# Attention of a Perceiver layer: loops unrolled, the softmax sums divided anew among GpSimd, DMA and TensorE

### What is the reference?

```python
x = x + _L0_xattn_ref(_layernorm(x, axis=-1), ctx_1024, ctx_1024, ...)
...
q = query @ Wq + bq          # and k, v of the context; split into 16 heads of 32
scores = jnp.einsum('bhqd,bhkd->bhqk', q, k) / jnp.sqrt(HEAD_DIM)
attn = jax.nn.softmax(scores, axis=-1)
out = jnp.einsum('bhqk,bhkd->bhqd', attn, v)
```

### What was edited?

The loops over pairs of heads become plain Python loops, so that every head has its own instructions. Units have four PSUM banks, scores still three; the bank of the denominators is gone, and the last sums use a bank of the units, which ScalarE then copies into the head's GpSimd total. The value products come in seven bursts a head (six and the tail) where there were eleven. Five quads a head (D) are summed by DMAs which GpSimd issues: the first writes the quad to `dma_sum`, and the others add to it, each after the one before has landed. One quad is left for TensorE (P) and ten for GpSimd (B, nine additions). The values of a head have one buffer, loaded when the head before has finished its value products. The diff, cut to its core:

```diff
-BURSTS = {6: (0,), 12: (1,), 18: (2, 3), 24: (4,), 30: (5, 6), 36: (7,), 42: (8, 9), 48: (10,), 54: (11,), 60: (12, 13)}
-TAIL_AT, TAIL = 2, (14, 15)
-DEN_AT, TURN_AT = 24, 60
+BURSTS = {12: (0, 1), 21: (2, 3), 30: (4, 5, 6), 40: (7, 8), 49: (9, 10), 58: (11, 12, 13)}
+TAIL_AT, TAIL = 3, (14, 15)
+DEN_AT, TURN_AT = 21, 58
-BANKS = 3
+BANKS, UNIT_BANKS = 3, 4
-OWNER = "BBBBBBBPBBPPBPBP"
-LAST_OWNER = "BBBBBBPPBPPPBPPP"
+OWNER = "BBBBBDBDBBDBDBDP"
+LAST_OWNER = "BBBBBDBDPPDPPPPP"
...
-        vh = sb("vh", [P, 2, KT, HD])
+        vh = sb("vh", [P, KT, HD])
...
-        den_sb = sb("den_sb", [P, 2, S])
+        dma_sum = sb("dma_sum", [P, 4 * S])
...
+        def den_bank(h):
+
+            return pass1[UNIT_BANKS - 1] if h >= H - 2 else pass1[(DEN_AT + AHEAD) % UNIT_BANKS]
...
+            for h in range(H):
...
+                if h < H - 1:
                     sp.wait_ge(pv_done, QUADS * (h + 1))
-                    load_v(h + 2, u)
-                    store_den(h, u)
+                    load_v(h + 1)
+                store_den(h)
...
+            def denominators(h):
+                bank = den_bank(h)
+                pe.wait_ge(dma_added, dma_adds(h))
+                if h < H - 2:
+                    pe.wait_ge(part_done, PARTS * (h + 2) + DEN_AT + AHEAD + 1)
+                if h < H - 1:
+                    for q in quads_of(OWNER, "P"):
+                        for j in range(4):
+                            pe.matmul(bank[j * HD:(j + 1) * HD, :], ones[:, 0:HD], prob[:, (4 * q + j) % SLOTS, :],
+                                      start=True, stop=False)
                 for j in range(4):
-                    m = pe.matmul(den_ps[j * HD:(j + 1) * HD, :], ones[:, 0:HD], pool_sum[:, u, j * S:(j + 1) * S], start=False, stop=True)
+                    pe.matmul(bank[j * HD:(j + 1) * HD, :], ones[:, 0:HD], dma_sum[:, j * S:(j + 1) * S], start=False, stop=False)
+                pe.wait_ge(pool_added, pool_adds(h))
+                for j in range(4):
+                    m = pe.matmul(bank[j * HD:(j + 1) * HD, :], ones[:, 0:HD], pool_sum[:, h % 2, j * S:(j + 1) * S],
+                                  start=False, stop=True)
                 m.then_inc(den_done, 1)
...
+            def fold(h, q):
+
+                n = quads_of(owners(h), "D").index(q)
+                pool.wait_ge(exp_done, KT * h + 4 * q + 4)
+                if n == 0:
+                    if h:
+                        pool.wait_ge(den_done, h)
+                    pool.dma_start(dma_sum[:, :], four(q)).then_inc(dma_added, 16)
+                else:
+                    pool.wait_ge(dma_added, dma_adds(h, q) - 16)
+                    pool.dma_start(dma_sum[:, :], four(q), accum_op=ALU.add).then_inc(dma_added, 16)
...
+            def denominators_out(h):
                 act.wait_ge(den_done, h + 1)
-                act.activation(den_sb[:, u, :], den_ps[:, :], ACT.Copy).then_inc(den_evac, 1)
+                act.activation(pool_sum[:, h % 2, 0:S], den_bank(h)[:, :], ACT.Copy).then_inc(den_evac, 1)
...
+                    if k == TAIL_AT + 1 and h:
+                        values_out(h - 1)
+                    exponential(h, k)
+                    if k == DEN_AT and h:
+                        denominators_out(h - 1)
```

More of the change, by code:

```diff
@@ L464, in owners, with quads_of, pool_adds, dma_adds @@
 def owners(h):
[L466 to L479, removed]
+    return LAST_OWNER if h == H - 1 else OWNER
+def quads_of(own, who):
+    return [q for q in range(QUADS) if own[q] == who]
+def pool_adds(h, q=QUADS - 1):
+    return (len(quads_of(OWNER, "B")) - 1) * h + max(sum(k <= q for k in quads_of(owners(h), "B")) - 1, 1)
+def dma_adds(h, q=QUADS - 1):
+    return 16 * (len(quads_of(OWNER, "D")) * h + sum(k <= q for k in quads_of(owners(h), "D")))
 def attend(nc, scratch, ident, ones, stacks, maxima, o_part, den_d):
@@ L503, in attend, with score_bank, beside, four @@
         KS, KM = 3 * HD, 3 * HD + 1
-        vh = sb("vh", [P, 2, KT, HD])
+        vh = sb("vh", [P, KT, HD])
         prob = sb("prob", [P, SLOTS, S])
         pool_sum = sb("pool_sum", [P, 2, 4 * S])
-        den_sb = sb("den_sb", [P, 2, S])
+        dma_sum = sb("dma_sum", [P, 4 * S])
         score = [ps(f"score{j}", [P, 512]) for j in range(BANKS)]
-        pass1 = [ps(f"pass1{j}", [P, 512]) for j in range(BANKS)]
+        pass1 = [ps(f"pass1{j}", [P, 512]) for j in range(UNIT_BANKS)]
         out_ps = ps("out_ps", [P, 512])
-        den_ps = ps("den_ps", [P, 512])
         keys_in = [[sem(f"keys_in{u}{c}") for c in range(LOADS)] for u in range(2)]
-        q1_in, q2_in, v_in = ([sem(f"{n}_in{u}") for u in range(2)] for n in ("q1", "q2", "v"))
+        q1_in, q2_in = ([sem(f"{n}_in{u}") for u in range(2)] for n in ("q1", "q2"))
+        v_in = sem("v_in")
         score_ready, exp_done, pv_done = sem("score_ready"), sem("exp_done"), sem("pv_done")
-        pool_added = sem("pool_added")
-        den_fed, den_done, o_evac, den_evac, den_stored = sem("den_fed"), sem("den_done"), sem("o_evac"), sem("den_evac"), sem("den_stored")
+        pool_added, dma_added = sem("pool_added"), sem("dma_added")
+        den_fed, den_done, o_evac, den_evac, den_stored = sem("den_fed"), sem("den_done"), sem("o_evac"), sem("den_evac"), [sem("den_stored0"), sem("den_stored1")]
         block = ctx.enter_context(nc.Block())
+        def score_bank(h, k):
+            if h == H - 1 and k % (2 * BANKS) >= BANKS:
+                return pass1[k % BANKS]
+            return score[(KT * h + k) % BANKS]
+        def den_bank(h):
+            return pass1[UNIT_BANKS - 1] if h >= H - 2 else pass1[(DEN_AT + AHEAD) % UNIT_BANKS]
+        TURN_UNIT = (TURN_AT + AHEAD) % UNITS
+        turn_bank = pass1[TURN_UNIT % UNIT_BANKS]
+        def beside(h, k):
+            n = k + AHEAD
+            return h + 1 + n // UNITS, n % UNITS
+        def four(k):
+            return prob[:, (4 * k) % SLOTS:(4 * k) % SLOTS + 4, :].rearrange("p a n -> p (a n)")
         @block.sync
@@ L523, in rows @@
             def rows(h):
-                return bass.ds(h * HD, HD)
+                return slice(h * HD, (h + 1) * HD)
             def load_q(q, q_in, h, u):
@@ L534, in load_keys, with load_v, store_den @@
                                  src[rows(h), c * n:(c + 1) * n]).then_inc(keys_in[u][c], 16)
[L536 to L540, removed]
+            def load_v(h):
+                sp.dma_start(vh[:, :, :].rearrange("p k d -> p (k d)"),
+                             v_d[h].rearrange("p b n -> p (b n)")).then_inc(v_in, 16)
+            def store_den(h):
                 sp.wait_ge(den_evac, h + 1)
[L542 to L549, removed]
+                sp.dma_start(den_d[:, h, :], pool_sum[0:P:HD, h % 2, 0:S]).then_inc(den_stored[h % 2], 16)
+            load_v(0)
+            for h in range(H):
+                u = h % 2
+                if h < H - 2:
                     sp.wait_ge(p1_ready, UNITS * (h + 1))
@@ L555, in _ @@
                     load_q(q2, q2_in, h + 2, u)
+                if h < H - 1:
                     sp.wait_ge(pv_done, QUADS * (h + 1))
-                    load_v(h + 2, u)
-                    store_den(h, u)
[L559 to L585, removed]
+                    load_v(h + 1)
+                store_den(h)
+            for u in range(2):
+                sp.wait_ge(den_stored[u], 8 * H)
@@ L587, in _, with unit @@
         @block.tensor
         def _(pe):
-            def unit(i, u, h, base, n):
+            def unit(h, n):
                 c, t = n // C, n % C
+                u, i = h % 2, h // 2
                 per = UNITS // LOADS
-                if n % per == 0 and not first_pair(i):
+                if i and n % per == 0:
                     pe.wait_ge(keys_in[u][n // per], 48 * i)
-                if n == 0:
+                if i and n == 0:
                     pe.wait_ge(q1_in[u], 48 * i)
-                freed = n - free_at(u, n)
-                pe.wait_ge(part_done, base + freed - (freed <= 0))
-                if n == 5:
+                if n >= UNIT_BANKS:
+                    pe.wait_ge(part_done, PARTS * h + n - UNIT_BANKS + 1)
+                else:
+                    pe.wait_ge(part_done, PARTS * (h - 1) + UNITS + n - UNIT_BANKS + 1)
+                if n == TURN_UNIT + UNIT_BANKS:
@@ L600, in unit, with turn @@
                     pe.wait_ge(turn_copied, h)
-                pe.matmul(pass1[bank_of(u, n)][:, :], q1[0:KS, u, t * P:(t + 1) * P],
+                if h > 1 and n == DEN_AT + AHEAD + UNIT_BANKS:
+                    pe.wait_ge(den_evac, h - 1)
+                pe.matmul(pass1[n % UNIT_BANKS][:, :], q1[0:KS, u, t * P:(t + 1) * P],
                           keys[0:KS, u, c * 512:(c + 1) * 512], start=True, stop=True).then_inc(p1_ready, 1)
-            def turn(u, h, beside):
-                pe.wait_ge(part_done, PARTS * (h + 1) + (3 if beside else 0))
+            def turn(h):
+                pe.wait_ge(part_done, PARTS * (h + 1) + (TURN_UNIT + 1 if h < H - 1 else 0))
```

(210 more changed lines are left out.)

### Where does the old version spend its time?

The page is one execution under the profiler, slowest core; times in us unless marked ns, Lnnn a source line. Parts: engine busy times, 40 slices in busy tenths (PEclk is TensorE's granted clock), DMA queues, the critical chain, the costliest instruction groups (busy, mean ns, idle before and its releaser), DMA issues. The chain is left out here.

```text
span 1541.7 us, 24447 instructions
## 1 busy us (share of the span) xinstructions
PE 1479.2 (96%) x7820; PEld 920.2 (60%) x7820; DVE 867.9 (56%) x1355; ACT 720.2 (47%) x1292; POOL 815.3 (53%) x207
## 2 busy tenths in 40 slices
PE   7999999999999999999999999999999995989899
PEld 6678888888655555545545545555555432667677
DVE  5233443343577677667677676776776702446442
ACT  4222222222366666666666666665665674431310
POOL 5000000000197798779779779778877984321332
PEclk9999999999899999999999999999999998989999
DMA  8377667666423233243242332323314004120020
GB/s 263 97 237 216 187 194 225 188 186 206 152 62 100 74 78 96 68 110 76 62 111 67 91 82 67 99 73 88 96 55 120 1 1 141 55 82 2 28 82 28
DMA packets 90682, 163.68 MB, mean 106 GB/s; under 512 B 8625, under 2 KB 41649, under 8 KB 83186
## 3 DMA queue, kind: packets, MB, share of 16 engines
q1 hardware_dynamic: 90610, 162.86, 36.5%
HBM read 102.14 MB, written 53.61 MB: 101 GB/s over the span
## 5 line engine op out<-in xcount | busy, mean ns | idle before, releaser
L691 DVE TENSOR_REDUCE parts<-pass 128x1 f32<-128x512 f32 x952 | 586.8, 683 | 235.0 <-PE pass L601 234.4
L730 POOL TENSOR_TENSOR pool_sum<-prob,pool_sum 128x2048 f32<-128x2048 f32 x141 | 645.9, 4581 | 13.6 <-ACT prob L758 0.5
L758 ACT ACTIVATE prob<-score 128x512 f32<-128x512 f32 x992 | 512.2, 611 | 295.5 <-PE score L622 283.8
L622 PE MATMUL score<-q,keys 97*128 97x512 f32 x992 | 412.7, 418 | 2.5 <-ACT prob L758 1.4
L601 PE MATMUL pass<-keys,q 96*128 96x512 f32 x952 | 396.8, 417 | 1.5 <-DVE parts L691 0.2
L727 POOL TENSOR_TENSOR pool_sum<-prob 128x2048 f32<-128x2048 f32 x16 | 73.4, 4588 | 524.8 <-ACT prob L758 524.8
L622 PEld LDWEIGHTS score<-q,keys 97*128 97x128 f32 x992 | 189.0, 191 | 184.1 <-issue 114.9
L636 PE MATMUL out_ps<-prob,vh 128*32 128x512 f32 x2048 | 259.6, 602 | 3.2 <-ACT prob L758 3.1
L601 PEld LDWEIGHTS pass<-keys,q 96*128 96x128 f32 x952 | 180.8, 190 | 96.5 <-DVE parts L691 72.8
L250 ACT ACTIVATE khi<-proj,bk_sb 128x512 fp32r<-128x512 f32 x64 | 43.8, 690 | 223.4 <-PE proj L386 211.4
L940 POOL TENSOR_TENSOR w_low<-w_raw,w_high 128x2048 fp32r<-128x2048 f32 x13 | 59.6, 4586 | 113.5 <-ACT w_high L1136 113.5
(11 more groups left out here) (192 smaller groups left out, 1324.7 us busy)
## 6 DMA issues: line engine op xcount, KB each, us to landing
keys<-keys_high SPq DMA_DIRECT2D x112, 256.0 KB, 4.7
keys_high<-khi SPq DMA_DIRECT2D x16, 1024.0 KB, 4.4
keys_low<-klo SPq DMA_DIRECT2D x16, 1024.0 KB, 7.8
values<-o_part SPq DMA_DIRECT2D x16, 1024.0 KB, 9.1
vh<-values SPq DMA_DIRECT2D x16, 1024.0 KB, 5.3
o_part<-in_ctxT SPq DMA_DIRECT2D x15, 1024.0 KB, 11.1
keys<-keys_low SPq DMA_DIRECT2D x56, 256.0 KB, 4.2
w_raw<-in_experts SPq DMA_DIRECT2D x8, 1024.0 KB, 5.2
```

The costliest lines, as they stand in the source:

```text
L622: pe.matmul(score_bank(u, h, k)[:, :], keys[0:KM, u, k * P:(k + 1) * P], q2[0:KM, u, :], start=True, stop=True).then_inc(score_ready, 1)
L691: dve.tensor_reduce(parts[:, n % C, n // C:n // C + 1], pass1[bank_of(u, n)][:, :], AX.X, ALU.max).then_inc(part_done, 1)
L730: pool.tensor_tensor(pool_sum[:, u, :], four(q), pool_sum[:, u, :], ALU.add).then_inc(pool_added, 1)
L758: act.activation(prob[:, k % SLOTS, :], score_bank(u, h, k)[:, :], ACT.Exp, scale=1.0 / math.sqrt(HD)).then_inc(exp_done, 1)
```

### How fast was the old version?

| what | before |
|---|---|
| median of three runs | 1542.44 us (1539.99 to 1543.01) |
| the profiled execution | 1543.42 us, span 1541.7 us |
| TensorE busy | 1479.2 us, 96% |
| VectorE busy | 867.9 us, 56% |
| ScalarE busy | 720.2 us, 47% |
| GpSimd busy | 815.3 us, 53% |
| main DMA queue, share of 16 engines | 36.5% |

### What happened to the run time?

The kernel now needs 2.2% more time.

The changed kernel takes 1574.25 us (1570.95 to 1579.8), the kernel before 1541.22 in the same comparison: a ratio of 1.0225, with a 95% interval of 1.0203 to 1.0248. It is slower.

A forecast was written before the change was run, and what follows sets the result against it. TensorE was taken to bound the attention stage at 55.5 us a head; 40 us saved on sums and 19 us on bursts gave 1483 us unhindered, and about 30 us returned made 1513 us, range 1484 to 1565.

The forecast's parts named there:

- The saving on TensorE: Attention stage: three fewer quads of sums save 2.7 us a head, four fewer bursts 1.2 us; 1483 us if unhindered.
- The term for what the head gives back: Attention head: waits for values, copies, longer tile stretches and GpSimd's folds return 2 us a head, about 30 us.
- the wait for the values: TensorE after the tail burst: the single-buffered load lands 5.3 us after issue, so TensorE waits 1 to 3 us a head.
- nearly full: GpSimd in a 51 us head: 41 us of additions, five DMA issues and waits for folds of about 7 us.
- the longer stretches of tiles: Attention loop: these and ScalarE's copies directly behind bursts may cost half a microsecond more.
- a route to slower: GpSimd: 10 us folds, waits of about 5 us before three folds, over 58 us a head, near 1580 us; slower 0.24.

### Why was the prediction wrong?

The forecast was 1513 us with 1484 to 1565 as range; the measured 1574.25 is slower than the kernel before. The main cause is the four accumulating DMAs, or folds, of each head: with them left out, and their four quads missing from the denominators, the changed kernel took 1474.28 us, 100 us less.

They act in two ways that stand at nearly the same height, so that neither cure alone helps much. First, they fill the DMA engines beside the load of the values, which now has one buffer and little time. SyncE issues it 1.2 us after the tail burst instead of 0.13, because its issues before that take longer, and it lands after 7.8 us instead of 4.9. So TensorE waits 5.1 us a head (76.9 us in all) instead of 0.8, and runs on at 1.2 GHz for a stretch. Second, GpSimd issues them in order between its additions and before each waits for the one before: its own round takes 55.6 us in a head where nothing waits for the values, as long as a whole head before the change (55.5). Loading the values in two parts removes the first and brought only 19 us (1555.67); leaving out two of nine additions relieves the second and brought nothing (1575.89); both together brought 77 us (1497.47).

Point by point:

- The saving on TensorE, fewer quads of sums and fewer bursts, was forecast as 3.9 us a head. It is real and larger: with neither folds nor the wait for values, the head took 49.9 us against 55.5, 5.6 us less. Of the difference of 1.7 us, 0.9 is that a tile inside a stretch came every 0.487 us before and every 0.471 there (means over 13 heads, some 55 such tiles a head); why is not shown, and the rest was not broken down.
- The term for what the head gives back is the step that failed: "I count 2 us a head returned", mostly waits for the values and for folds. The mechanisms were the right ones, but the term was sized too small by a factor of four: the head came to 58.0 us against 49.9, so about 8 us were returned. Of these the wait for the values is 5.1 us, where 1 to 3 had been forecast. That forecast started from the 5.3 us that the load took in the kernel before, where no fold ran, and left some 2 us at most for a fold beside it; with the folds the load took 7.8 us and was issued about 1 us late.
- The lower clock behind a wait was not in the sum at all. Between the start of the delayed burst and the last sums, less a wait for a fold there, the changed kernel took 9.5 to 10.7 us in 14 heads, 10.2 as a mean (469.73 to 480.25 us in one of them); the kernel without folds, whose waits for the values are 1.3 us at most in these heads, took 8.2 (616.94 to 625.18). That is 2.0 us a head. Waits for the last fold add 0.4 us a head (6.5 us in all). With the wait for the values that makes 7.5 of the 8.1 us.
- GpSimd as "nearly full" was right in kind: 41 us of additions were forecast, and with the values loaded in two parts a head showed 42.9 us of additions, 9.6 us of waits for folds and 3.1 us of issuing. What was missed is that this alone takes back the whole saving: that kernel, without any wait for the values, took 56.2 us a head.
- Half a microsecond a head had been allowed for the longer stretches of tiles and for ScalarE's copies behind the bursts. With the folds left out and the values in two parts TensorE showed no such wait in its loop.
- The prediction also named a route to slower: folds of some 10 us, GpSimd over 58 us a head, 1580 us. That it came so close to 1574.25 is partly luck, for only half the reason was there: folds landed after 7.8 us as a median, up to 11.8, and GpSimd's round of 55.6 us was just covered by the wait for the values.

What stays open: how much of a fold's 7.8 us is the accumulation itself and how much the traffic it shares the engines with; plain copies in the folds' place were not tried. The unrolling, the fourth bank for units and the new bursts were not tried alone either.

### What carries over to other kernels?

That no compute engine does a sum does not make it free. Moved to accumulating DMAs, its bytes delayed the other loads in flight (medians against the kernel without folds: values 7.8 us and 4.9, keys 5.2 to 5.7 and 4.2 to 4.7), and its issuing engine waited in order for the one before. Count the round of the issuing engine (its own work, plus each fold's latency less the work that lies between two folds) and compare it with the period that is wanted; and look which load loses its slack in the same stretch, above all one whose second buffer was given up. When one cure moves little, ask what stands right below it: here each of two limits hid the other.

### What did the runs show of the hardware?

An accumulating DMA of 1 MB within SBUF occupied the DMA engines for about 5.4 us against 2.9 for a plain copy. This is an estimate from the queue's shares: 16 plain copies are 3.2% of 1472.6 us, 47 us or 2.9 each; in the changed kernel 16 plain and 62 accumulating ones are 24.2% of 1575.5 us, 381 us, which leaves 334 for the 62. Both figures contain some contention. The Trainium skill, in "Collectives: The Full Stack", section "The bandwidth ceiling: the fold count and why AG ≠ RS ≠ AR", explains for a reduce between cores that adding in the DMA engines needs two source reads, and puts it at half the rate of a copy. The ratio of 1.8 here agrees; the second read itself is not shown by these runs.

TensorE came back at half clock behind the longer waits: 0.50 over the two microseconds behind a wait of 4.90 us, and 0.52 behind one of 4.97 us in the kernel before with one buffer. In that kernel waits of some 2 to 3 us went either way: behind one of 2.30 us the clock was 0.53 (474 to 476 us), behind one of 2.75 us it stayed at 1.00 (1189 to 1191 us). Behind all 15 waits in the kernel without folds, 0.48 to 2.08 us, the same burst took its usual 1.92 us.
